# Edge stage of a two-layer graph network: the index columns are copied by GpSimd instead of ScalarE

## Chip, cores and metric

One core of one Trainium2 chip runs the whole program in a single launch. The metric is device time in microseconds; the kernel before is given as the median of three runs. A profile of one further execution stands beside it, and all durations below come from that execution.

## What is computed

The graph has 6250 nodes of 128 features and 200000 edges, sorted by destination. Two layers follow one another:

```python
h = relu(layernorm(x))
x = x + gcn(h)                 # two graph convolutions, 128 -> 64 -> 128, degree-normalised
h = relu(layernorm(x))
w = silu(edge_attr @ We1 + be1) @ We2 + be2    # 200000 edges, 64 -> 128 -> 128
m = w * (h[src] @ Wlin)                        # one row of a node table per edge
agg = segment_sum(m, dst)
x = x + h + silu(agg @ Wn1 + bn1) @ Wn2 + bn2
```

The change lies in the part from `w` to `agg`, called the edge stage here.

## The kernel before

**Stages.** The first 1519 us sort out the edges, build an adjacency matrix by blocks, do both graph convolutions by matmul, and write the table `lin_table` (`h @ Wlin`, one row of 512 bytes for each node) to HBM. The edge stage follows up to about 3500 us, and then a node MLP of 13 batches.

**Groups and turns.** The edge stage takes 1024 edges at a time: 196 groups (G) of 8 tiles (U) of 128 edges. Four groups (RING) make a turn; there are 49 turns. Each group of a turn has its own slot s of the ring: a slot of `gat` (the gathered rows), of `ea` (edge attributes) and of `idx` (source indices, 128 partitions x 8 columns). All indices lie ready in `idx_all`, one column for each tile.

**Who does what for group g.**
- SP loads the edge attributes (L471), and issues 18 single-row copies for each group from turn 2 on (`fetch_rows`, L382).
- TensorE transposes them (`turn_ea`), runs both layers of the edge network (`layer1` L1543, `layer2` L1550 and L1554), and sums the messages by destination with one-hot matrices (L1571).
- ScalarE (`edge_act`, L783) copies the transposed attributes out of PSUM (L786) and applies SiLU (L791). Then, for all turns but the last two, it loads 14 row addresses into registers (L386) and issues 14 single-row DMAs (L390). Together with SP's 18 these fetch 32 rows in each group, so that the eighth tile of a turn's last group needs no gather (slot 3 has 7 gathers in turns 1 to 47, and 3 in the last turn). Last in a group comes `after_gather` (L672): wait until slot s of the group before has been gathered, then copy the 8 index columns of the group four further on into `idx` (`next_idx`, L666), and count `lin.idx_ready` up by one.
- GpSimd (`gather_turn`, L583) waits for those indices (L585) and for the messages of the group that had the slot before (L586, `msg_ready`), steps a counter (L587), and issues 7 or 8 gathers, each an indirect DMA of 128 rows (L544). In all they are 1516. The instruction reads one column of `idx`.
- VectorE multiplies gathered rows and weights (`messages`, L1208, or L1202 and L1204 where a tile came by single rows), builds the one-hot matrices (L1212, L1242) and adds the sums (L1225).

**What sets the order.** Each engine works through its own queue in order; there is no planner. A wait holds everything behind it on that engine. In ScalarE's queue a group is: wait for the transposes, L786, wait for layer 1, L791 twice, L386, L390 x14, then `after_gather`. The gather of group g+4 can start when the message of group g has been made, so GpSimd can be up to three groups ahead of VectorE.

The index part of the kernel before is, on ScalarE and on GpSimd:

```python
def next_idx(ps, g, s):
    act.activation(idx[:, s, :], idx_all[:, bass.ds(g * U, U)], ACT.Copy).then_inc(ps.idx_ready, 1)
def after_gather(ps, it, s, less=0):
    act.wait_ge(ps.gathered[s], it * (16 * (U - less)) + 16 * U)
    next_idx(ps, (it + 1) * RING + s, s)
```

Of the kernel before, what the change touches and what calls it, by code (L numbers as in the profile page):

```python
# [29 lines left out]
U = Q * T  # L30
GE = P * U
G = -(-N_EDGES // GE)
RING = 4
# [17 lines left out]
ASIDE = U - 1  # L51
# [2 lines left out]
ACT_ROWS = P - SP_ROWS  # L54
ROW_BYTES = F * 4
LAST_TILES = -(-TAIL // P)
PARTS = 3
TW = PARTS * HID
EPS = 1e-5
# [6 lines left out]
def gnn_kernel(nc, x, src, dst, edge_attr, W1, b1, W2, b2, We1, be1, We2, be2, Wlin, Wn1, bn1, Wn2, bn2, out):  # L66
    ctx = ExitStack()
    with ctx:
        def sb(name, shape, dt):
            return ctx.enter_context(nc.sbuf_tensor(name, shape, dt))  # L70

        def sem(name):
            return ctx.enter_context(nc.semaphore(name))
# [4 lines left out]
        lin_table = nc.dram_tensor("lin_table", (NB * P, F), fp32, kind="Internal").ap()  # L78
# [8 lines left out]
        eps_col = sb("eps_col", [P, 1], fp32)  # L87
        ones3 = sb("ones3", [PARTS, P], bf16)
        zeros_b = sb("zeros_b", [P, P], bf16)
# [11 lines left out]
        bn2_all = sb("bn2_all", [P, F], fp32)  # L101
        be2_rows = sb("be2_rows", [PARTS, F], fp32)
        be2_hi = sb("be2_hi", [PARTS, F], bf16)
        be2_mid = sb("be2_mid", [PARTS, F], bf16)
        be2_lo = sb("be2_lo", [PARTS, F], bf16)
        be2_res = sb("be2_res", [PARTS, F], fp32)
# [45 lines left out]
        idx_all = sb("idx_all", [P, NC], int32)  # L152
# [33 lines left out]
        idx = sb("idx", [P, RING, U], int32)  # L186
        gat_w = part(shared2, 0, RING * U * F)
        gat = gat_w.rearrange("p (s u f) -> p s u f", s=RING, u=U)
# [144 lines left out]
        lin = Pass("lin")  # L333
# [17 lines left out]
        passed = sem("passed")  # L351
# [42 lines left out]
        def group_span(eng, regs, g):  # L394

            eng.load(regs, bounds[0:1, bass.ds(g * 2, 2)])
# [122 lines left out]
        @block.gpsimd  # L519
        def _(pool):  # L520
            pool.memset(raw_d[:, 1, :], PAD_DST).then_inc(raw_set, 1)

            pool.iota(raw_s[:, 1, :], pattern=[[1, GE]], base=0, channel_multiplier=0).then_inc(raw_set, 1)
            pool.memset(xr[:, NB - 1, :], 0.0).then_inc(raw_set, 1)
            pool.iota(iota_i[:, :], pattern=[[1, P]], base=0, channel_multiplier=0).then_inc(pool_consts, 1)
            pool.iota(base_i[:, :], pattern=[[-P, NB + 1]], base=0, channel_multiplier=0).then_inc(pool_consts, 1)
            pool.memset(ident[:, :], 0.0).then_inc(pool_consts, 1)
            pool.memset(ones3[:, :], 1.0).then_inc(pool_consts, 1)
            pool.memset(zeros_b[:, :], 0.0).then_inc(pool_consts, 1)
            pool.memset(eps_col[:, :], EPS).then_inc(pool_consts, 1)  # L530
            pool.iota(col_i[:, :], pattern=[[1, WC]], base=0, channel_multiplier=0).then_inc(pool_consts, 1)
            pool.memset(ones_col[:, :], 1.0).then_inc(pool_consts, 1)
            pool.memset(flip[:, :], 0.0).then_inc(pool_consts, 1)
            pool.memset(count_sb[:, 0:LOW], 0.0).then_inc(pool_consts, 1)
            pool.memset(count_sb[:, 2 * LOW:3 * LOW], 0.0).then_inc(pool_consts, 1)
            pool.wait_ge(pool_consts, N_POOL - 2)
            pool.affine_select(out=flip[:, :], in_=flip[:, :], compare_op=ALU.not_equal, fill=1.0, base=1 - P,
                               pattern=[[1, P]], channel_multiplier=1).then_inc(pool_consts, 1)
            pool.affine_select(out=ident[:, :], in_=ident[:, :], compare_op=ALU.not_equal, fill=1.0, base=0,
                               pattern=[[-1, P]], channel_multiplier=1).then_inc(pool_consts, 1)  # L540

            def gather(ps, table, dest, s, tiles=U):
                for j in range(tiles):
                    pool.indirect_dma_start(  # L544
                        out=dest(s, j), out_offset=None, in_=table,
                        in_offset=bass.IndirectOffsetOnAxis(ap=idx[:, s, j:j + 1], axis=0)).then_inc(ps.gathered[s], 16)

            def edge_pass(ps, table, dest, used, per):

                for s in range(RING):  # L550
                    pool.wait_ge(ps.idx_ready, s + 1)
                    gather(ps, table, dest, s)
                with pool.Fori(1, ITERS) as it:
                    for s in range(RING):
                        pool.wait_ge(ps.idx_ready, it * RING + (s + 1))
                        pool.wait_ge(used, (it * RING + (s - RING + 1)) * per)
                        pool.sem_inc(passed, 1)
                        gather(ps, table, dest, s)

            pool.wait_ge(over_ready, 1)  # L560
            over = pool.alloc_register("over_pool")
            pool.load(over, over_i[0:1, 0:1])
            with pool.If_ne(over, 0):
                for i in range(2):
                    pool.wait_ge(table_stored[i], 16)
                    edge_pass(gcn[i], gcn_table[i], lambda s, j: gat_b[:, s, j * TW:(j + 1) * TW], gcn[i].rows_used, 1)

            rows = lin_table.rearrange("(b p) c -> p b c", p=P)
            pool.sem_inc(rows_free, 1)
            with pool.Fori(0, BATCHES) as k:  # L570
                pool.wait_ge(ln2.out, k + 1)
                pool.sem_inc(passed, 1)
                pool.dma_start(rows[:, bass.ds(k * RB, RB), :], c1[:, 0:RB, :]).then_inc(ln2.stored, 16)  # L573
                pool.wait_ge(ln2.stored, k * 16 + 16)
                pool.sem_inc(rows_free, 1)
            pool.wait_ge(ln2.out, BATCHES + 1)
            pool.dma_start(rows[:, NB - 1:NB, :], c1[:, 0:1, :]).then_inc(ln2.stored, 16)
            pool.wait_ge(ln2.stored, 16 * (BATCHES + 1))

            def linear_rows(s, j):  # L580
                return gat[:, s, j, :]

            def gather_turn(it, tiles):  # L583
                for s in range(RING):
                    pool.wait_ge(lin.idx_ready, it * RING + (s + 1))  # L585
                    pool.wait_ge(msg_ready, (it * RING + (s - RING + 1)) * 2)  # L586
                    pool.sem_inc(passed, 1)  # L587
                    gather(lin, lin_table, linear_rows, s, tiles if s == RING - 1 else U)
            for s in range(RING):
                pool.wait_ge(lin.idx_ready, s + 1)  # L590
                gather(lin, lin_table, linear_rows, s)
            with pool.Fori(1, ITERS - 1) as it:
                gather_turn(it, ASIDE)
            gather_turn(ITERS - 1, LAST_TILES)


        @block.scalar
        def _(act):
# [66 lines left out]
            def next_idx(ps, g, s):  # L665
                act.activation(idx[:, s, :], idx_all[:, bass.ds(g * U, U)], ACT.Copy).then_inc(ps.idx_ready, 1)  # L666

            def first_idx(ps):
                for s in range(RING):
                    next_idx(ps, s, s)  # L670
# [5 lines that stand above are left out]
# [119 lines left out]
                        act.sem_inc(passed, 1)  # L795
                    fetch_rows(act, act_list, rows[0], rows[1], rows[2], SP_ROWS, ACT_ROWS // RING, act_rows_in)

            first_idx(lin)
            edge_act(0)
            act.wait_ge(lists_in, 32)  # L800
            act.activation(act_list, act_list, ACT.Copy, scale=float(ROW_BYTES)).then_inc(lists_ready, 1)
# [4 lines left out]
            def act_turn(it, par=None):  # L806
                for s in range(RING):
                    edge_act(it * RING + (s + 1), None if par is None else (it + 1, par, s))
                    after_gather(lin, it, s, 1 if s == RING - 1 else 0)
            act_turn(0, 1)  # L810
            with act.Fori(0, PICKS // 2) as i:
                act_turn(i * 2 + 1, 0)
                act_turn(i * 2 + 2, 1)
# [17 lines left out]
        def _(dve):  # L831
# [386 lines left out]
            def one_hots(g, s):  # L1218
                dve.wait_ge(next_hot, hots)
                dve.sem_inc(passed, 1)  # L1220
                compare(hot_f[s % 2], dst_f[:, bass.ds(g * U, U)]).then_inc(lin.hot, 1)
# [41 lines left out]
            for s in range(1, RING):  # L1263
                g = (ITERS - 1) * RING + s
                group_span(dve, span, g - 1)
                messages(g, ITERS, s, rows_of=LAST_TILES if s == RING - 1 else U)
                one_hots(g, s)
# [383 lines left out]
```

## Time and profile before

| | us |
|---|---|
| median of 3 runs | 3532.49 (3532.3 to 3537.48) |
| the profiled execution | 3531.68 |
| its span, first to last instruction | 3530.0 |
| busy: TensorE / VectorE / GpSimd / ScalarE | 2882.3 / 2119.1 / 1446.2 / 961.0 |
| edge stage: first gather starts | 1519.47 |
| edge stage: last gather starts | 3488.97 |

Busy time leaves out what an engine's sequencer does: register steps, waits, branches and the issuing of DMAs from SP and ScalarE. These appear as an engine's name with a q (ACTq, POOLq) in the chain of waits. An idle time with the releaser "issue" is one in which the engine waited for nothing that the profile shows. Line numbers are those of the kernel before.

### The profile page before, as it was taken

What the parts mean: (1) busy time and instruction counts of PE and PEld (TensorE: products, weight loads), DVE (VectorE), ACT (ScalarE), POOL (GpSimd) and SP (SyncE); (2) the same over time, 40 slices, a digit from 0 to 9 for tenths busy, and PEclk for the clock granted to TensorE, in tenths of its full rate; (3) what the DMA queues carried; (4) which work ended last, traced back from release to release, by engine and by line L of the source; (5) the groups of instructions that cost most, each with busy time, mean ns of one, the idle gap of its engine ahead of it and who ended that gap; (6) DMA issues with size and microseconds to landing.
All of it is one profiled execution on the core that took longest, in us unless ns stands there. A gap on an engine that the chain in (4) does not pass through costs nothing.

```text
span 3530.0 us, 82895 instructions
## 1 busy us (share of the span) xinstructions
PE 2882.3 (82%) x19882; PEld 2112.8 (60%) x19883; DVE 2119.1 (60%) x4806; ACT 961.0 (27%) x2058; POOL 1446.2 (41%) x1549
## 2 busy tenths in 40 slices
PE   5979999999999969977777777777777777777778
PEld 4742456777777769945555555555555555555556
DVE  7999999999999854444443443443443443443344
ACT  4110234455666511121211211212112111121122
POOL 0000000000000000067777777777677777777774
PEclk8989999999999989978888888888888888888889
DMA  2000011222222279733333333333333333333332
GB/s 61 0 0 1 38 58 76 88 92 111 111 111 111 111 280 352 294 81 82 81 78 82 81 75 79 78 76 76 77 78 75 79 78 76 79 78 75 79 76 74
DMA packets 289446, 325.50 MB, mean 92 GB/s; under 512 B 236303, under 2 KB 249640, under 8 KB 276606
## 3 DMA queue, kind: packets, MB, share of 16 engines
q1 hardware_dynamic: 234382, 218.90, 18.8%
q0 software_dynamic: 49504, 102.66, 11.0%
q14 instruction: 277, 2.27, 0.2%
q10 hardware_dynamic: 5264, 1.36, 0.2%
q8 instruction: 19, 0.31, 0.0%
HBM read 237.69 MB, written 85.09 MB: 91 GB/s over the span
## 4 chain that ended last, share of the span: by engine, by line
PE 45%; ACTq 25%; issue 18%; DVE 5%; ACT 4%; POOL 2%; DVEq 1%; DMA 0%; SPq 0%; POOLq 0%
ACTq L390 19%; PE pb L1395 9%; PE pa L1395 9%; PE pa L1543 9%; PE pc L1389 6%; ACTq L386 6%; PE pd L1389 5%; ACT shared L786 3%; PE pd L1353 3%; POOL shared L544 2%; PE pf L1355 1%; PE pb L1480 1%; DVE shared L1030 1%; DVE loop L1030 1%; PE pb L1554 1%
## 5 line engine op out<-in xcount | busy, mean ns | idle before, releaser
L544 POOL DMA_INDIRECT shared<-lin_table,idx x1516 | 1431.3, 944 | 540.7 <-issue 445.0
L1543 PE MATMUL pa<-shared,we_sb 64*128 64x512 f32 x784 | 306.2, 868 | 489.3 <-ACT shared L786 489.0
L573 POOL DMA_DIRECT2D lin_table<-c x12 | 9.2, 770 | 1497.2 <-issue 1307.2
L1225 DVE TENSOR_TENSOR agg<-agg,pf 128x128 f32 x98 | 28.2, 288 | 747.3 <-PE pf L1571 730.6
L1554 PE MATMUL pb<-we_sb,shared 128*128 128x128 f32 x3136 | 461.7, 291 | 0.0
L1554 PEld LDWEIGHTS pb<-we_sb,shared 128*128 128x128 f32 x3136 | 386.2, 194 | 90.4 <-issue 90.0
L1030 DVE TENSOR_SCALAR shared<-col_h,shared 128x784 bf16<-128x784 f16 x1092 | 402.7, 416 | 5.2 <-issue 4.4
L1543 PEld LDWEIGHTS pa<-shared,we_sb 64*128 64x128 f32 x784 | 76.5, 238 | 526.5 <-ACT shared L786 525.3
L666 ACT ACTIVATE idx<-idx_all 128x8 int32 (+1 forms) x196 | 40.5, 208 | 1153.3 <-issue 1153.3
L791 ACT ACTIVATE shared<-pa,be_col 128x512 f32<-128x512 f32 x392 | 248.2, 684 | 360.5 <-PE pa L1543 360.5
L1208 DVE TENSOR_TENSOR shared<-pb,shared 128x512 f32<-128x512 f32 x345 | 233.5, 686 | 159.3 <-DMA shared<-lin_table,idx 101.2
L1395 PE MATMUL pb<-shared,c 128*128 128x392 bf16 x1568 | 303.9, 329 | 1.6 <-DVE shared L1030 0.9
L1571 PEld LDWEIGHTS pf<-shared 128*128 128x128 f32 x1568 | 281.4, 277 | 2.9 <-DVE shared L1212 2.1
L1571 PE MATMUL pf<-shared 128*128 128x128 f32 x1568 | 281.3, 355 | 1.9 <-DVE shared L1212 1.9
L1389 PE MATMUL pc<-table_sb,shared 128*128 128x192 bf16 x2450 | 236.7, 248 | 33.8 <-DVE table_sb L975 33.2
L1389 PEld LDWEIGHTS pc<-table_sb,shared 128*128 128x128 bf16 x2450 | 225.8, 142 | 48.3 <-issue 34.2
L1212 DVE TENSOR_TENSOR shared<-pe_iota,dl_f 128x1024 f32<-128x1024 f32 x196 | 239.9, 1224 | 6.7
L1535 PEld LDWEIGHTS pd<-ident,shared 128*128 128x128 f32 x784 | 111.2, 179 | 216.0 <-issue 216.0
L697 ACT ACTIVATE shared<-pa 128x784 bf16<-128x784 f32 x196 | 161.2, 822 | 285.5 <-PE pa L1395 285.5
L1212 DVE TENSOR_TENSOR shared<-pe_iota,dst_f 128x1024 f32<-128x1024 f32 x196 | 237.8, 1213 | 0.0
L697 ACT ACTIVATE shared<-pb 128x784 bf16<-128x784 f32 x196 | 161.5, 824 | 268.7 <-PE pb L1395 268.7
L1389 PE MATMUL pd<-table_sb,shared 128*128 128x192 bf16 x2352 | 225.4, 246 | 0.0
(238 smaller groups left out, 4101.4 us busy)
## 6 DMA issues: line engine op xcount, KB each, us to landing
adjacency<-shared SPq DMA_DIRECT2D x49, 1568.0 KB, 5.6
shared<-adjacency SPq DMA_DIRECT2D x49, 1568.0 KB, 8.5
table_sb<-lin_table SPq DMA_DIRECT2D x3384, 0.5 KB
shared<-in_edge_attr_dram SPq DMA_DIRECT2D x195, 256.0 KB
table_sb<-lin_table ACTq DMA_DIRECT2D x2632, 0.5 KB
shared<-lin_table,idx POOLq DMA_INDIRECT x1516
lin_table<-c POOLq DMA_DIRECT2D x12, 256.0 KB, 6.8
out_dram<-xr SPq DMA_DIRECT2D x12, 256.0 KB
```

The costliest lines, as they stand in the source:

```text
L390: eng.dma_start(aside[par][row:row + 1, :].bitcast(uint8), lin_bytes[:, bass.ds(at, ROW_BYTES)]).then_inc(rows_in[par], 16)
L544: pool.indirect_dma_start(out=dest(s, j), out_offset=None, in_=table, in_offset=bass.IndirectOffsetOnAxis(ap=idx[:, s, j:j + 1], axis=0)). ...
L697: act.activation(adj[i][:, w * WC:(w + 1) * WC].rearrange("p (h c) -> p h c", h=2), win_ps[w % 2][:, :, 0:WC // 2], ACT.Copy, accum_out=co ...
L791: act.activation(act_t[:, h, :], pa[:, h, :], ACT.Silu, bias=be1_col[:, :]).then_inc(hid_act, 1)
L1030: return dve.tensor_scalar(to, col_h[:, :], keys[i][:, ahead:KC][:, bass.ds(tile, 1)], float(-WC * w), ALU.subtract, ALU.is_equal)
L1208: dve.tensor_tensor(msgs[s % 2][:, h, :, :], pb[:, h, :].rearrange("p (i f) -> p i f", f=F), rows[:, h, :, :], ALU.mult).then_inc(msg_read ...
L1212: return dve.tensor_tensor(to[:, :, :], iota_ps.rearrange("p (a d) -> p a d", a=1).to_broadcast([P, U, P]), bc(offsets, P), ALU.is_equal)
L1389: last = pe.matmul(bank[:, 0:TW], by_source[:, h, :], table_sb[:, h, :], start=(h == 0), stop=(h == NB - 1))
L1395: last = pe.matmul(ps[:, h, 0:WC // 2], lo, col[:, h * WC // 2:(h + 1) * WC // 2], start=first, stop=end)
L1543: pe.matmul(pa[:, h, :], we1_sb[half, :], ea_t[half, :], start=True, stop=True).then_inc(hid_mm, 1)
L1554: last = pe.matmul(pb[:, h, i * F:(i + 1) * F], act_t[:, h, i * P:(i + 1) * P], we2_sb[:, :], start=False, stop=(i == 3))
L1571: last = pe.matmul(lin_sums[s % 2], msgs[s % 2][:, h, i, :], hot_f[s % 2][:, 2 * i + h, :], start=(h == 0 and i == 0), stop=(h == 1 and i ...
```

## The change

The copies move to GpSimd, column by column. `column` copies one index column from `idx_all` into `idx`. `linear_gather` copies two columns ahead of a group's first gather; then for each gather it waits until the column it needs has been copied, copies the column two further on, and issues the gather. For the last two gathers of a group there is no column left, and a counter step (`passed`) stands in place of the copy. `lin.idx_ready` counts columns now and no longer groups. On ScalarE `first_idx(lin)` and the four `after_gather` of each turn go, with their waits for the gathers. The edge passes of the other branch, which this data doesn't take, keep theirs.

```diff
+TURN_TILES = RING * U - (U - ASIDE)
...
-            def linear_rows(s, j):
-                return gat[:, s, j, :]
+            def column(g, s, j):
+                pool.tensor_copy(idx[:, s, j:j + 1], idx_all[:, bass.ds(g * U + j, 1)]).then_inc(lin.idx_ready, 1)
+
+            def linear_gather(g, s, before, tiles=U):
+                column(g, s, 0)
+                column(g, s, 1)
+                for j in range(tiles):
+                    pool.wait_ge(lin.idx_ready, before + (j + 1))
+                    if j + 2 < tiles:
+                        column(g, s, j + 2)
+                    else:
+                        pool.sem_inc(passed, 1)
+                    pool.indirect_dma_start(
+                        out=gat[:, s, j, :], out_offset=None, in_=lin_table,
+                        in_offset=bass.IndirectOffsetOnAxis(ap=idx[:, s, j:j + 1], axis=0)).then_inc(lin.gathered[s], 16)
...
                 for s in range(RING):
-                    pool.wait_ge(lin.idx_ready, it * RING + (s + 1))
                     pool.wait_ge(msg_ready, (it * RING + (s - RING + 1)) * 2)
                     pool.sem_inc(passed, 1)
-                    gather(lin, lin_table, linear_rows, s, tiles if s == RING - 1 else U)
+                    linear_gather(it * RING + s, s, it * TURN_TILES + (RING * U - TURN_TILES + s * U), tiles if s == RING - 1 else U)
             for s in range(RING):
-                pool.wait_ge(lin.idx_ready, s + 1)
-                gather(lin, lin_table, linear_rows, s)
+                linear_gather(s, s, s * U)
...
-            first_idx(lin)
             edge_act(0)
...
                     edge_act(it * RING + (s + 1), None if par is None else (it + 1, par, s))
-                    after_gather(lin, it, s, 1 if s == RING - 1 else 0)
```

## Rows read from the trace of the kernel before

**Rows 1.** The page, span and busy time of each engine.
```profile
span 3530.0 us, 82895 instructions
PE 2882.3 (82%) x19882; PEld 2112.8 (60%) x19883; DVE 2119.1 (60%) x4806; ACT 961.0 (27%) x2058; POOL 1446.2 (41%) x1549
```

**Rows 2.** The page, the chain that ended last, by line.
```profile
ACTq L390 19%; PE pb L1395 9%; PE pa L1395 9%; PE pa L1543 9%; PE pc L1389 6%; ACTq L386 6%; PE pd L1389 5%; ACT shared L786 3%; PE pd L1353 3%; POOL shared L544 2%; PE pf L1355 1%; PE pb L1480 1%; DVE shared L1030 1%; DVE loop L1030 1%; PE pb L1554 1%
```

**Rows 3.** Timeline of GpSimd, early: start us, length us, instruction, idle before and releaser.
```profile
1559.55 0.94 POOL L544 DMA_INDIRECT shared<-lin_table,idx  x1 [0.30 <-issue]
...
1791.90 0.94 POOL L544 DMA_INDIRECT shared<-lin_table,idx  x1 [0.30 <-issue]
```

**Rows 4.** The same timeline: first gather, two turns later on, last gather.
```profile
1519.47 1.02 POOL L544 DMA_INDIRECT shared<-lin_table,idx  x1 [1.54 <-DMA lin_table<-c]
...
2394.44 0.94 POOL L544 DMA_INDIRECT shared<-lin_table,idx  x1 [3.63 <-DVE shared L1208]
...
2476.35 0.94 POOL L544 DMA_INDIRECT shared<-lin_table,idx  x1 [3.60 <-DVE shared L1208]
...
3488.97 0.94 POOL L544 DMA_INDIRECT shared<-lin_table,idx  x1 [0.30 <-issue]
```

**Rows 5.** Timeline of ScalarE: L786 of two groups that are eight groups apart.
```profile
2443.38 0.60 ACT L786 ACTIVATE shared<-pd 128x512 f32<-128x512 f32 x1
...
2525.25 0.60 ACT L786 ACTIVATE shared<-pd 128x512 f32<-128x512 f32 x1
```

**Rows 6.** Chain of waits, end of two groups on ScalarE: start us, us, what.
```profile
2432.56 0.21 ACTq L390
...
2432.80 0.04 ACTq L674
...
2433.12 0.60 ACT shared L786
...
2443.11 0.06 ACTq L666
...
2443.21 0.05 ACT idx L666
...
2443.38 0.61 ACT shared L786
```

**Rows 7.** The page, costliest groups: count | busy us, mean ns | idle before.
```profile
L544 POOL DMA_INDIRECT shared<-lin_table,idx x1516 | 1431.3, 944 | 540.7 <-issue 445.0
```

**Rows 8.** Instructions of L666: duration ns min/median/max, first and last start us.
```profile
L666 ACT ACTIVATE idx<-idx_all x196: 198/208/211, 1517.0 to 3471.6; 128x8 int32 x184, 128x8 int32<-128x8 int32 x12
```

**Rows 9.** Chain of waits, a group's border on GpSimd.
```profile
1602.03 0.94 POOL shared L544
...
1602.99 0.03 POOLq L585
...
1603.07 0.04 POOLq L586
...
1603.15 0.02 POOLq L587
...
1603.27 0.94 POOL shared L544
```

**Rows 10.** Timeline of GpSimd at the program's start: small instructions.
```profile
4.42 0.09 POOL L532 MEMSET ones_col<- 128x1 bf16 x1
4.45 0.19 POOL L533 MEMSET agg<- 128x128 f32 x1
4.59 0.14 POOL L534 MEMSET agg<- 98x64 f32 x1
...
4.98 0.29 POOL L537 TENSOR_SCALAR_AFFINE_SELECT agg<-agg 128x128 f32<-128x128 f32 x1 [0.16 <-POOL agg L535]
5.22 0.74 POOL L539 TENSOR_SCALAR_AFFINE_SELECT ident<-ident 128x128 f32<-128x128 f32 x1
```

**Rows 11.** Groups of instructions by line, 1560 to 3480 us.
```profile
L1242 DVE TENSOR_SCALAR dl_f<-dst_f,neg_base 128x8 f32 (+1 forms) x190 | 52.9, 278 | 0.0
```

## Prediction

> **What bounds the kernel now.** I read the page's busy times and its chain first. TensorE is busy most, but the chain names ScalarE's queue at L390 (single-row DMA issues) as the largest share, and GpSimd's gather L544 with 2% only [rows 1, 2]. Both belong to the edge stage, which fills the span from 1519 us on. So I asked which of the two sets its pace, and when.
>
> GpSimd's timeline answers for the beginning. From 1559.55 to 1791.90 us, six turns of 31 gathers, nothing else stands on the engine: 232.35 us / 186 = 1.249 us a gather, 0.944 of it busy and 0.30 a gap in which the engine waits for nothing that shows [rows 3]. A turn is 38.7 us and GpSimd is the limit. Later it is not: from the gather at 2394.44 to the one at 2476.35 two turns take 81.9 us, 41.0 a turn, and the first gather of each such pair waits some 3.6 us for the message of four groups earlier [rows 4]. What is slower there is ScalarE's queue: eight groups (two turns) from 2443.38 to 2525.25 us, again 81.9 us, with row issues at L390 right up to the next group's index copy [rows 5, 6]. In the first turns it lives on a lead, in the later ones GpSimd runs up to the end of its four-slot ring and then waits.
>
> How much does GpSimd wait in all? 1516 gathers [rows 7] at 1.249 are 1893 us; from the first start (1519.47) to the end of the last (3488.97 + 0.94) are 1970.4 [rows 4]. So GpSimd has **77 us of slack** in the edge stage. What follows the last gather, 40.1 us up to the span's 3530.0, needs its rows and then runs the node MLP; it moves with it. The profiled execution took 3531.7 us, 0.8 below the median of the runs, 3532.5. The sum goes against 3531.7.
>
> **What the change removes.** 196 index copies of ScalarE (0.208 us each) with their waits for the gathered slot [rows 8]. In ScalarE's own chain they stand between the last row issue and L786: 0.32 us with the L674 step (2432.80 to 2433.12), of which about 0.2 goes; 0.27 without it (2443.11 to 2443.38), of which 0.11 goes, as the steps of L784 and L785 stay [rows 6]. Mean 0.155 x 188 groups of the turns with row issues (47 turns) = 29 us, if ScalarE stays the limit. GpSimd no longer waits for them either; that is part of the 77 us. No DMA is added or moved: the gathers, the row issues and SP's queue are as before.
>
> **What it adds.** 1516 copies of one column, 128x1 int32, on GpSimd, each with a column address that needs a register step, and a wait with a register value ahead of each gather. The trace has no copy on GpSimd, so I bound it.
>
> First, the sequencer. At a group's border it runs three steps (L585 to L587) only after the gather has ended: end 1602.97, first step 1602.99, next 1603.07, next 1603.15, next gather 1603.27 [rows 9]. So a step costs 0.08 us, and 0.12 us passes from the last one to the gather. The border gap is 0.30, the same as inside a group: something else of a gather lasts that long too, and small steps fit beside it. A column copy with its register step I take at 0.11: the step's 0.08 and the 0.03 after which one small instruction of GpSimd follows another [rows 10]; ScalarE's copy has 0.10 from its step (2443.11) to the engine's start (2443.21) [rows 6].
>
> At the **first gather of a group** three columns stand in a row behind the wait for the message: copy 0, copy 1, the wait's value (0.08), copy 2. The index wait of L585 goes, the new one comes behind the border's steps, so the gap grows by at most 3 x 0.11 + 0.08 = 0.41 us. x196 = **80 us**. Copy 0 has 0.2 us to finish before its wait is looked at, so I add no stall.
>
> The **gathers inside a group** with a copy ahead (five in a group of eight, four in one of seven, none in the last one of three: 148 x 5 + 47 x 4 = 928): 0.02 after the end, a wait value 0.08, a copy 0.11, then 0.12 to the gather, 0.33 against 0.30 today. That is 0.03 if the copy itself hides in the gap. If the engine is free for it only when the 0.30 is up, the copy's own time is added: the nearest row is a memset of the same shape, 0.09 us [rows 10]. I take the middle, 0.06, since the copy is pushed some 0.2 us after the end and so half of it can lie in the gap: 928 x 0.06 = **56 us**. The last two gathers of each group have a wait and a step in place of a copy, as the border has now: nothing, hidden in the 0.30.
>
> Sum on GpSimd: 80 + 56 = 136 us. Its turn becomes 38.7 + 136 x 31/1516 = 41.5 us, above the 41.0 less 4 x 0.155 = 40.4 that ScalarE's queue then needs: GpSimd is the limit throughout, the 77 us of waits are gone, and ScalarE's relief is hidden behind the gathers. 3531.7 - 77 + 136 = **3591 us**, 1.7% more.
>
> **Bounds.** From below: copies and steps free on GpSimd, ScalarE's 29 us gained, 3503; a few more if the waits it loses let it lead further, 3500. From above: a copy that reads costs more than a memset. The affine select (128x128, reads SBUF) takes 0.24 us from start to start, a 128x128 memset 0.14, a 128x1 memset 0.03 (4.42 to 4.45) [rows 10]; taking the 0.11 of a memset's 127 columns (0.14 less 0.03, rounded) off the select leaves 0.13 for one column with a read. Put in series that is 928 x 0.13 = 121, and 196 x (0.41 + 2 x 0.13) = 131 at the borders, 252 us: 3707. Below zero on GpSimd there is nothing: no gather does less work.
>
> A row against a rule. The memset's recorded 0.09 us is three times the distance to the next start, 0.03 [rows 10]. The Trainium skill (Perfetto Trace Analysis, GPSIMD Engine Instruction) says to time GpSimd instructions by the spacing of their starts and not by the duration shown. By that the serial copy would be 0.03 and the inner term 0.03 x 928 = 28 in place of 56, 3563 in all. Against it, the same skill (GPSIMD Engine Reference, Performance pitfalls for Q7 kernels) counts some 102 cycles for each small read command, which by its 1.2 GHz is an estimate of 0.085 us that no memset here has: 0.12 in series, 0.12 x 928 = 111 for the inner term, 3646 in all. No row here shows a GpSimd read so small.
>
> **Rivals.**
> (A) *Faster: the sequencer works ahead.* If GpSimd's queue takes the steps and copies while a gather runs, or within its 0.30 gap, the copies cost nothing. ScalarE then stays the limit and its 29 us come off: 3503 us. For it: three steps at the border cost nothing today [rows 9]. Against it: they start only behind the gather's end. It decides below 40.4 - 38.7 = 1.7 us a turn, 0.055 us a gather, and ends in no change where the added GpSimd time reaches 77 us.
> (B) *Much slower: a copy has a gap of its own.* If an instruction between gathers waits out a gap of 0.30 before or behind it as a gather does, 0.39 x 1516 = 591, about 4046 us. For it: the 0.30 gap is there without a cause that shows. Against it: the small memsets follow one another in 0.03 us [rows 10].
> (C) *Slower: VectorE in the way.* GpSimd reads SBUF beside VectorE now. The step at L1242 works from SBUF to SBUF, 190 x 0.278 = 53 us in the stage [rows 11]; were each to hold a copy for its whole length, 3591 + 53 = 3644. It needs a copy to meet it every time, so I hold it for partial at most. The Trainium skill (SBUF — State Buffer, Who interferes with whom) names tensor_scalar among the operations that can lock the ports shared with GpSimd for a whole instruction.
> (D) *The copies are removed but not missed.* ScalarE stops copying and GpSimd pays about its slack, 70 to 84 us added: within 0.2% of today.
>
> **How the numbers follow.** 0.2% (7 us) is about what a measurement of this kernel can tell from no change. My case (3560 to 3640) 0.48, A 0.24, D 0.07, C or a slow read (3640 to 3707) 0.13, B and all beyond 3707 0.08. Hence faster 0.24, no change 0.07, slower 0.69. The range takes in all but B: 3500 to 3707. Slower cases alone: 3545 to 3707.
>
> **What would show it.** Right: GpSimd's gap before a group's first gather near 0.7 us, inside near 0.36 with a copy and 0.30 without; no wait for L1208 left; a turn near 41.5 us all through; the messages 2 to 3 us behind their gathers; ScalarE idle ahead of L786. Wrong: gaps still at 0.30 and the 3.6 us waits still there (A); gaps of 0.6 and more inside a group (B); gaps long only where L1242 runs (C).

## Result and the profile after

The changed kernel takes 3671.41 us (median of 8 runs, 3668.97 to 3673.08) against 3532.60 for the kernel before (8 runs): ratio 1.0389, 95% interval 1.0378 to 1.0401. It is slower by 139 us. 59 were forecast: the side was right, the size was not.

The page of the changed kernel: span, busy times and the chain by line.

```profile
span 3670.0 us, 87102 instructions
PE 2969.8 (81%) x19882; PEld 2164.8 (59%) x19883; DVE 2096.3 (57%) x4806; ACT 929.9 (25%) x1862; POOL 1749.3 (48%) x3065
...
POOL shared L593 26%; PE pb L1405 9%; PE pa L1405 8%; POOL idx L582 8%; PE pc L1399 5%; PE pd L1399 5%; PE pd L1363 3%; POOLq L582 2%; PE pf L1365 1%; PE pb L1490 1%; DVE shared L1040 1%; DVE loop L1040 1%; POOLq L588 0%; PE pa L1483 0%; DVEq L1040 0%
```

The chain has changed hands: ScalarE's row issues led it [rows 2], now it is the gathers (L593 here) and the column copies (L582). The waits of the edge stage say the same (engine, line, waited for: us in total, times, longest).

```profile
DVE shared L1218 <- DMA shared<-lin_table,idx: 1255.1, 191, 8.0
...
POOL shared L593 <- POOL idx L582: 235.6, 1070, 0.5
```

VectorE now waits for the gathered rows in nearly every group, and GpSimd waits for no message any more: the 3.6 us waits of [rows 4] are gone. GpSimd is the limit from the first turn to the last. Its timeline, around the border between two turns and at the first gather of two turns that lie 36 turns apart:

```profile
1645.42 0.97 POOL L593 DMA_INDIRECT shared<-lin_table,idx  x1 [0.15 <-POOL idx L582]
1646.69 0.95 POOL L593 DMA_INDIRECT shared<-lin_table,idx  x1 [0.30 <-issue]
1647.95 0.94 POOL L593 DMA_INDIRECT shared<-lin_table,idx  x1 [0.30 <-issue]
1648.90 0.55 POOL L582 COPY idx<-idx_all 128x1 int32 x3
1649.96 0.96 POOL L593 DMA_INDIRECT shared<-lin_table,idx  x1 [0.51 <-POOL idx L582]
1650.92 0.20 POOL L582 COPY idx<-idx_all 128x1 int32 x1
1651.28 0.96 POOL L593 DMA_INDIRECT shared<-lin_table,idx  x1 [0.15 <-POOL idx L582]
1652.25 0.19 POOL L582 COPY idx<-idx_all 128x1 int32 x1
1652.60 0.97 POOL L593 DMA_INDIRECT shared<-lin_table,idx  x1 [0.15 <-POOL idx L582]
...
1779.70 0.96 POOL L593 DMA_INDIRECT shared<-lin_table,idx  x1 [0.51 <-POOL idx L582]
...
3336.66 0.97 POOL L593 DMA_INDIRECT shared<-lin_table,idx  x1 [0.51 <-POOL idx L582]
```

Read the starts. Inside a group two gathers with a copy between them lie 1.32 us apart (1649.96, 1651.28, 1652.60), 0.07 more than in [rows 3]. Two without lie 1.26 apart (1646.69, 1647.95). Across the border it is 2.01 (1647.95 to 1649.96), 0.76 more. A turn takes (3336.66 - 1779.70) / 36 = 43.25 us in place of 38.7. Over all starts of the trace a gather with a copy ahead takes 0.077 more than 1.249 on average, a gather without one 0.01. Of the 4.5, 19 inner copies make 1.5 and the eight gathers without a copy 0.1, so 3.0 are left for four borders, 0.75 each. Hence the account, where the other 392 gathers are those inside a group without a copy:

| term on GpSimd | forecast | measured |
|---|---|---|
| 928 gathers with a copy ahead | 0.06 each, 56 us | 0.077 each, 71 us |
| the borders of groups | 0.41 each, 80 us | 0.75 each in the loop, 142 us in all |
| the other 392 gathers | nothing | 0.01 each, 4 us |
| waits that go | -77 us | -77 us |
| sum | +59 us | +140 us |

The border makes 62 of the 81 us of error, the copies inside a group 15. Its chain of waits shows what is late there, and what isn't elsewhere:

```profile
1645.42 0.47 POOL shared L593
...
1646.30 0.02 POOLq L600
...
1646.38 0.05 POOLq L582
...
1646.62 0.04 POOLq L588
...
1646.69 0.95 POOL shared L593
...
1648.90 0.32 POOL idx L582 x2
1649.22 0.04 issue
1649.26 0.19 POOL idx L582
1649.45 0.29 issue
1649.74 0.03 POOLq L588
...
1649.96 0.48 POOL shared L593
```

The steps of the coming border (L600, L582 twice, L588) run at 1646.30 to 1646.66, two gathers ahead of it. Then the sequencer stands at the wait for copy 0, which the engine reaches at 1648.90 only, when the last gather has ended. After the third copy has ended (1649.45) GpSimd stays idle for another 0.5 us, where behind a copy inside a group it is 0.15.

The same run-ahead was in the trace of before. The first gather of turn 2's second group is the 72nd (32 of turn 0, 31 of turn 1, 8 of a group), and the timeline of before has it here:

```profile
1608.27 0.94 POOL L544 DMA_INDIRECT shared<-lin_table,idx  x1 [0.30 <-issue]
```

The steps of [rows 9] stand at 1602.99 to 1603.15, four gathers ahead of it. They are not the steps of a border that the engine has just reached.

**Theory** from here on: a column copy between gathers costs the engine 0.07 us. A border costs more because the sequencer, which otherwise has the next gathers ready in advance, is stopped by the wait for copy 0 and then needs its time for the next gather while the engine idles. **Rivals:** the price belongs to the copies in a row; it belongs to the border itself; any copy stops the sequencer; the waits cost and the copies are free; ScalarE's relief hides part of it.

### The profile page after: what moved, and what is told of

Read it like the earlier page. It is cut to its first block, busy times and chain, and to the rows that moved or that the text cites. A ratio compares the mean times of both kernels' runs of the same rounds, so it can differ in the third digit from the quotient of the medians.

```text
span 3670.0 us, 87102 instructions
## 1 busy us (share of the span) xinstructions
PE 2969.8 (81%) x19882; PEld 2164.8 (59%) x19883; DVE 2096.3 (57%) x4806; ACT 929.9 (25%) x1862; POOL 1749.3 (48%) x3065
## 4 chain that ended last, share of the span: by engine, by line
PE 34%; POOL 34%; issue 23%; DVE 4%; POOLq 2%; DVEq 1%; DMA 0%; ACT 0%; SPq 0%; ACTq 0%
POOL shared L593 26%; PE pb L1405 9%; PE pa L1405 8%; POOL idx L582 8%; PE pc L1399 5%; PE pd L1399 5%; PE pd L1363 3%; POOLq L582 2%; PE pf L1365 1%; PE pb L1490 1%; DVE shared L1040 1%; DVE loop L1040 1%; POOLq L588 0%; PE pa L1483 0%; DVEq L1040 0%
## 5 line engine op out<-in xcount | busy, mean ns | idle before, releaser
L593 POOL DMA_INDIRECT shared<-lin_table,idx x1516 | 1455.5, 960 | 363.4 <-POOL idx L582 237.0
L1218 DVE TENSOR_TENSOR shared<-pb,shared 128x512 f32<-128x512 f32 x345 | 224.4, 686 | 1285.1 <-DMA shared<-lin_table,idx 1283.8
L1564 PE MATMUL pb<-we_sb,shared 128*128 128x128 f32 x3136 | 569.2, 337 | 0.0
L1564 PEld LDWEIGHTS pb<-we_sb,shared 128*128 128x128 f32 x3136 | 481.3, 235 | 112.2 <-issue 111.7
L1560 PE MATMUL pb<-be_parts,ones 3*128 3x512 bf16 x392 | 170.8, 436 | 324.9 <-DVE shared L1218 324.5
L798 ACT ACTIVATE shared<-pd 128x512 f32<-128x512 f32 x196 | 117.0, 597 | 1224.7 <-issue 1222.7
L582 POOL COPY idx<-idx_all 128x1 int32 (+1 forms) x1516 | 280.4, 194 | 14.6 <-DMA lin_table<-c 1.3
L1560 PEld LDWEIGHTS pb<-be_parts,ones 3*128 3x128 bf16 x392 | 36.2, 92 | 384.6 <-issue 362.2
L1581 PE MATMUL pf<-shared 128*128 128x128 f32 x1568 | 245.2, 323 | 1.9 <-DVE shared L1222 1.9
L1581 PEld LDWEIGHTS pf<-shared 128*128 128x128 f32 x1568 | 242.9, 244 | 3.1 <-DVE shared L1222 2.8
```

The costliest lines, as they stand in the source:

```text
L582: pool.tensor_copy(idx[:, s, j:j + 1], idx_all[:, bass.ds(g * U + j, 1)]).then_inc(lin.idx_ready, 1)
L593: pool.indirect_dma_start(out=gat[:, s, j, :], out_offset=None, in_=lin_table, in_offset=bass.IndirectOffsetOnAxis(ap=idx[:, s, j:j + 1], ...
L1218: dve.tensor_tensor(msgs[s % 2][:, h, :, :], pb[:, h, :].rearrange("p (i f) -> p i f", f=F), rows[:, h, :, :], ALU.mult).then_inc(msg_read ...
L1560: pe.matmul(pb[:, h, :], ones3[:, :], be2_parts[:, :, :].rearrange("p i f -> p (i f)"), start=True, stop=False)
L1564: last = pe.matmul(pb[:, h, i * F:(i + 1) * F], act_t[:, h, i * P:(i + 1) * P], we2_sb[:, :], start=False, stop=(i == 3))
L1581: last = pe.matmul(lin_sums[s % 2], msgs[s % 2][:, h, i, :], hot_f[s % 2][:, 2 * i + h, :], start=(h == 0 and i == 0), stop=(h == 1 and i ...
```

## Experiments

Each time is compared with the kernel before on the same chip; its median there was 3530.65 us for the first four, 3532.68 for the next two, 3529.71 for the last three.

**1. Columns 0 and 1 copied a group ahead.** In the changed kernel the two counter steps at a group's end become the next group's first copies.

```diff
-                column(g, s, 0)
-                column(g, s, 1)
...
+                    if j + 2 == tiles and used is not None:
+                        pool.wait_ge(lin.gathered[to], used)
...
-                    else:
-                        pool.sem_inc(passed, 1)
+                    elif following is not None:
+                        column(following, to, j + 2 - tiles)
```

> The changed kernel, with columns 0 and 1 of the next group copied ahead of the last two gathers of this group (behind a wait for that slot's gathers of a turn ago). Still 1516 copies and all waits. Theory (a copy costs a gather 0.07 us; the other 0.6 to 0.7 us at a border is the stop of GpSimd's sequencer, which waits for copy 0 behind the last gather and so cannot prepare the next one meanwhile): the border goes from 1.98 to 1.32 us from start to start, 1516 x 0.07 = 106 us on GpSimd, 3532 - 77 + 106 = 3561 us. Rival (the border is dear because it is a border: message wait and turn bookkeeping): border stays near 2 us, 3671 us.

Measured: 3575.81 us, ratio 1.0130 (1.0113 to 1.0147). From its timeline, a stretch that is longer than a group:

```profile
2510.34 0.97 POOL L597 DMA_INDIRECT shared<-lin_table,idx  x1 [0.15 <-POOL idx L582]
2511.31 0.19 POOL L582 COPY idx<-idx_all 128x1 int32 x1
2511.66 0.97 POOL L597 DMA_INDIRECT shared<-lin_table,idx  x1 [0.15 <-POOL idx L582]
...
2522.26 0.97 POOL L597 DMA_INDIRECT shared<-lin_table,idx  x1 [0.15 <-POOL idx L582]
```

Nine spacings in 11.92 us, 1.324 each, with a border among them: border and inside are alike. 96 of the 139 us are gone, with the same 1516 copies and the same number of waits for them. The border as such is not dear. The time is 15 us above what was expected. In the profiled execution, which was 6 us below the median, the spacings are 0.078 longer than 1.249 on average, 118 us in all in place of 106; what else the median holds was not followed up.

**2. One copy for a whole group, a group ahead; and 3. one copy for a whole group, at the border.** Both let GpSimd copy 128x8 in one instruction, 196 in all, and ScalarE nothing. They differ in where the copy stands and how soon it is waited for.

```diff
# 2, ahead of the third gather, for the next group
+                    if j == AT and following is not None:
...
+                        next_columns(following, to)
# 3, behind the message wait, for this group
+                pool.tensor_copy(idx[:, s, :], idx_all[:, bass.ds(g * U, U)]).then_inc(lin.idx_ready, 1)
+                pool.wait_ge(lin.idx_ready, g + 1)
```

> GpSimd copies, but a whole group (128x8) in one instruction, ahead of the third gather of the group before: 196 copies, each waited for six gathers later. ScalarE copies nothing. Theory: 196 x 0.07 = 14 us on GpSimd, well under its 77 us of slack, so ScalarE's queue is the limit, relieved by some 29 us: 3503 us. Rival (any copy of GpSimd between gathers stops its sequencer, wherever the wait for it stands): 196 x 0.7 = 137 us, 3532 - 77 + 137 = 3592 us.

> As the one before, but each group's copy stands at its border, behind the message wait, and is waited for at once: 196 copies, 196 stops. Theory: a stop costs 0.6 us besides the copy's 0.07, so the border is near 1.9 us and the sum 196 x 0.67 = 131 us, 3532 - 77 + 131 = 3586 us. Rival (the border's price is that of three copies in a row on the engine, no stop): one copy, 196 x 0.07 to 0.25 = 14 to 49 us, below the slack: ScalarE's limit, 3503 us.

Measured: 3515.95 us ahead, ratio 0.9960 (0.9946 to 0.9974), 13 us above what was expected, and 3595.81 us at the border, ratio 1.0186 (1.0169 to 1.0203), 10 us above. 80 us lie between them, with the same copies. The chain of waits of number 3 at a border:

```profile
2519.51 0.95 POOL shared L589
2520.46 0.21 POOL idx L585
2520.67 0.02 issue
2520.69 0.02 POOLq L587
2520.71 0.76 issue
2521.47 0.96 POOL shared L589
```

One copy, then its wait is met (2520.69), then 0.76 us of nothing until the gather. In the timeline of number 2 the gather behind the copy starts after 0.16:

```profile
1749.51 0.94 POOL L597 DMA_INDIRECT shared<-lin_table,idx  x1 [0.30 <-issue]
1750.45 0.20 POOL L587 COPY idx<-idx_all 128x8 int32 x1
1750.82 0.98 POOL L597 DMA_INDIRECT shared<-lin_table,idx  x1 [0.16 <-POOL idx L587]
1752.10 0.95 POOL L597 DMA_INDIRECT shared<-lin_table,idx  x1 [0.31 <-issue]
```

So at this border it is not the copy: it is the stop. The 128x8 copy costs 0.06 at its own gather (1.31) and 0.03 at the next (1.28). The border of number 3 takes 1.96 (2519.51 to 2521.47), so its stop costs some 0.6 beside the copy. No row shows what is done in the 0.76 us; it is called preparation here. Number 2 beats both kernels, the kernel before by 0.4%.

The row of copies has a share, and the changed kernel shows how large it is. Its first turn stands ahead of the loop, with constants as column addresses and wait values: the first register step of a copy (L582) comes at 1559.8. A border in it:

```profile
1529.71 0.94 POOL L593 DMA_INDIRECT shared<-lin_table,idx  x1 [0.30 <-issue]
1530.66 0.44 POOL L582 COPY idx<-idx_all 128x1 int32<-128x1 int32 x3
1531.24 0.97 POOL L593 DMA_INDIRECT shared<-lin_table,idx  x1
```

The same three copies in a row, with the same wait for copy 0, take 1.53 from start to start, 0.28 more than a plain gather. So do all seven borders outside the loop (1.53 to 1.54, first and last turn); the 188 in the loop take 1.99 on average. In the trace's records the wait for copy 0 hangs on the third copy in the first turn, and on the register step ahead of it in the loop (1649.13), which is the sequencer's own. In number 3 it hangs on a counter step of the sequencer (L587 above), in the first turn as well, and there its border is as dear as later although nothing needs a register step:

```profile
1529.95 0.95 POOL L589 DMA_INDIRECT shared<-lin_table,idx  x1 [0.30 <-issue]
...
1531.91 0.97 POOL L589 DMA_INDIRECT shared<-lin_table,idx  x1 [0.81 <-POOL idx L585]
```

So of the 0.75 at a border of the changed kernel, 0.28 belong to the row of three copies and the other 0.46 or so to the stop. A wait that an instruction of the engine carries did not stop the sequencer; one that the sequencer has to take itself did.

**4. No index copies at all.** After the first four groups nobody copies; the gathers read the same indices again, so the wrong rows are multiplied.

```diff
-                    pool.wait_ge(lin.idx_ready, before + (j + 1))
-                    if j + 2 < tiles:
-                        column(g, s, j + 2)
```

> No index copies by any engine after the first four groups: the gathers of each slot read the first group's indices again, so the wrong rows come, in the same number and size. Theory: GpSimd's gathers at 1.249 us with slack, ScalarE's queue the limit with its copies gone: 3503 us, a turn near 40.4 us. Rival (ScalarE's copies were not on its path, or VectorE or TensorE set the later turns): 3532 us, a turn of 41.0 us.

Measured: 3515.35 us, ratio 0.9953 (0.9936 to 0.9969). With the row issues as they are, this is what the gathers cost without any copy, and number 2 reaches it. ScalarE's relief is worth some 15 us, not the 29 expected for both. Where a group's issues end directly ahead of L786, the 0.32 us of [rows 6] is 0.16 in number 2 (chain of waits, L813 and L814 are the steps that stay, L815 is L786):

```profile
2645.87 0.04 ACTq L813
...
2645.94 0.04 ACTq L814
...
2646.03 0.60 ACT shared L815
```

Yet from turn 14 to turn 46 ScalarE's turn shrinks by 0.32 us only (40.96 to 40.64, starts of L786 and L815), about half of the forecast's 4 x 0.155 = 0.62; why was not settled.

**5. A spare copy ahead of each gather of the kernel before.** ScalarE keeps its copies; GpSimd copies one column into a tile that no one reads.

```diff
+                    pool.tensor_copy(spare[:, s, j:j + 1], idx_all[:, bass.ds(g * U + j, 1)]).then_inc(spare_ready, 1)
```

> The kernel before, ScalarE's copies kept, with a one-column copy into a spare tile ahead of each of GpSimd's 1516 gathers. Nothing waits for a copy until four groups later, so no wait is ever late. Theory: 0.07 us each on GpSimd, 1516 x 0.07 = 106 us against 77 of slack: 3532 - 77 + 106 = 3561 us, starts 1.32 us apart, border and inside alike. Rival (the copies themselves hide in the gap of 0.30; only the waits for them cost): 3532 us, starts 1.25 us apart in the early turns.

Measured: 3566.50 us, ratio 1.0104 (1.0087 to 1.0121). The copies do not hide in the 0.30 gap, with no wait near them. From the timeline:

```profile
2511.33 0.96 POOL L585 DMA_INDIRECT shared<-lin_table,idx  x1 [0.15 <-issue]
2512.29 0.20 POOL L584 COPY spare<-idx_all 128x1 int32 x1
2512.65 0.97 POOL L585 DMA_INDIRECT shared<-lin_table,idx  x1 [0.15 <-issue]
```

1.32 from start to start again: the gap behind the gather is gone, a copy of 0.20 stands there, and 0.15 follow it.

**6. The changed kernel, with ScalarE still copying** into a spare tile, its waits for the gathered slots included.

```diff
+                    act.wait_ge(lin.gathered[s], it * (16 * (U - less)) + 16 * U)
+                    act.activation(spare[:, s, :], idx_all[:, bass.ds(((it + 1) * RING + s) * U, U)], ACT.Copy)
```

> The changed kernel, with ScalarE still waiting for each gathered slot and copying its 8 columns, into a spare tile that nobody reads. Theory: GpSimd is the limit throughout, ScalarE's relief is hidden: 3671 us, no change. Rival (ScalarE's relief is part of the 3671, so the copies on GpSimd cost more than the sum of its gaps shows): up to 29 us more, 3700 us.

Measured: 3673.58 us (3669.86 to 3676.21), ratio 1.0402 (1.0385 to 1.0419), against the changed kernel's 3671.41 (3668.97 to 3673.08). The ranges overlap: of ScalarE's relief no more than a few us can be in its time.

**7. The group's copy one gather ahead of the border**, not six.

```diff
-                    if j == AT and following is not None:
+                    if j == tiles - 1 and following is not None:
```

> As the kernel with one copy per group ahead, but the copy stands ahead of the last gather of the group before, so that one gather, not six, lies between it and the border where it is waited for. Theory (a stop exposes the 0.77 us that the sequencer needs from its release to the start of the next gather; one gather of 0.97 us running meanwhile covers it): border at 1.25 us, 3516 us as with six. Rival (a stop has a fixed price at the border, whatever still runs): border near 1.9 us, 3590 us.

Measured: 3515.00 us, ratio 0.9958 (0.9941 to 0.9975). The timeline at such a border:

```profile
1754.33 0.94 POOL L595 DMA_INDIRECT shared<-lin_table,idx  x1 [0.30 <-issue]
1755.28 0.20 POOL L585 COPY idx<-idx_all 128x8 int32 x1
1755.64 0.97 POOL L595 DMA_INDIRECT shared<-lin_table,idx  x1 [0.16 <-POOL idx L585]
1756.91 0.95 POOL L595 DMA_INDIRECT shared<-lin_table,idx  x1 [0.31 <-issue]
```

The wait at the border (1756.91) is for the copy at 1755.28, and the gather behind it comes after 1.27, which is no more than the 1.28 behind the next gather in number 2: one gather between them covers the 0.76 us. The price has no fixed place; it is what no running gather covers.

**8 and 9. Who sets the later turns?** In the version of number 2 and in the kernel before, ScalarE issues 12 single rows in each group in place of 14, SP 20 in place of 18.

```diff
-SP_ROWS = 72
+SP_ROWS = 80
```

> The kernel with one copy per group ahead, and the single rows split 80 to SP and 48 to ScalarE in place of 72 and 56: ScalarE issues 12 rows in each group, not 14. Theory (ScalarE's queue sets its 40.6 us a turn): 2 x 0.30 x 4 = 2.4 us less a turn, then GpSimd is the limit with 38.7 + 4 x 0.09 = 39.1 us a turn, 3532 - 77 + 18 = 3473 us. Rival (VectorE, TensorE or the landing of the rows sets it): 3516 us.

> The kernel before with the rows split 80 and 48 alone. Theory (its 77 us of GpSimd's waits come from ScalarE's queue): 41.0 - 2.4 = 38.6 us a turn on ScalarE, as long as GpSimd's 38.7, so most of the 77 us goes: 3455 to 3480 us. Rival: 3532 us.

Measured: 3468.86 us, ratio 0.9829 (0.9813 to 0.9846), and 3450.69 us, ratio 0.9775 (0.9759 to 0.9792), 4 us below the expected range. The gathers in both traces, 8 and then 9 (busy, mean ns, idle before and what ended it):

```profile
L597 POOL DMA_INDIRECT shared<-lin_table,idx x1516 | 1436.6, 948 | 435.4 <-issue 402.8 <-POOL idx L587 28.2 <-DVE shared L1235 4.4
```

```profile
L544 POOL DMA_INDIRECT shared<-lin_table,idx x1516 | 1430.5, 944 | 463.9 <-issue 455.7 <-ACT idx L666 3.7 <-DVE shared L1208 3.0
```

Of the waits of [rows 7] only the gaps of 0.30 are left. The 77 us came from ScalarE's row issues, and two rows a group moved to SP were enough to free them. With GpSimd the limit, its own copies stand in the time: the version with them is 18 us slower, 196 x 0.09. The best version measured leaves the copies on ScalarE.

## Why the prediction missed

- **What bounds the kernel**: right. GpSimd early, ScalarE's queue later, 77 us of waits (numbers 8 and 9).
- **"It runs three steps only after the gather has ended"**: this reading of [rows 9] failed. The steps belonged to a border four gathers later. That they cost nothing was put down to a gap beside which they fit; they cost nothing because the sequencer is far ahead. All sums of steps of 0.08 and 0.11 rested on it.
- **The border, "Copy 0 has 0.2 us to finish before its wait is looked at, so I add no stall"**: this is the step that failed, a stall put at nothing. A border measured 0.75 and not 0.41. The wait is looked at early, stops the sequencer until the engine has come to copy 0, and the next gather's preparation (0.76 us in number 3) is left uncovered (numbers 1, 3 and 7). The three copies in a row were even over-priced: without the stop they cost 0.28, in the first turn.
- **Inside a group**: 0.06 taken, 0.077 measured, and it was luck that they lie so close: the 0.06 was the middle of two sums of steps, while the copy's price is the engine's (number 5).
- **The last two gathers of a group cost nothing**: nearly right. The first of them lies 1.27 us behind the one before (1645.42 to 1646.69), as the gather behind a copy is itself longer, 0.97.
- **The row against the rule**: the copies are recorded 0.19 us long. The first three of the stage, in one row of the timeline, `1519.91 0.43`, start some (0.43 - 0.19) / 2 = 0.12 apart, and between gathers a copy costs 0.077. The Trainium skill (Perfetto Trace Analysis, GPSIMD Engine Instruction) advises to time GpSimd instructions by the spacing of their starts and not by the recorded duration, and this trace agrees: 0.12 apart against 0.19 recorded. The prediction's estimate of 0.12 with a read command of the Trainium skill (GPSIMD Engine Reference, Performance pitfalls for Q7 kernels) comes out near the 0.12 of copies in a row and is too dear for the 0.077 between gathers; no row here shows the read command itself.
- **Rivals**: A was half seen: the sequencer does work ahead, but a copy still takes engine time, and the wait undoes the working ahead at each border. B (0.39 a copy) did not happen. C did not show: in the whole trace no copy is longer than 0.25 us at a median of 0.19.
- **ScalarE's 29 us**: 15 by number 4, and at most a few us of it in the changed kernel (number 6).

## What to carry to other kernels

When an engine's steps cost nothing, find out how far ahead of the engine they ran before taking them as a price list: count which instruction they belong to. A wait on an engine's own result was cheap here if one long instruction lay between the two, or if an instruction of the engine carried the wait; it cost the preparation of the next gather if the sequencer itself had to stand at it. So copy ahead across the border of a group, not only inside it. Before work is moved to an engine, ask how much slack it has and what gave it that slack: here a change of two rows a group was worth five times the copies that were moved.

## What the hardware showed unexpectedly

- GpSimd's sequencer ran four gathers ahead of its engine (1602.99 against 1608.27), and a gather that it could not prepare in advance started 0.76 us after its release (number 3).
- Three copies in a row with a wait for the first of them cost 0.28 us where the third copy carried the wait, and 0.75 where a step of the sequencer did (changed kernel, first turn and loop).
- A copy of one column and one of eight cost about the same between gathers: 0.077 us (changed kernel) and 0.09 us (number 8). The gather behind a copy was recorded 0.97 us long, and 0.944 otherwise.
- The gap of 0.30 us behind a gather is no room for a copy: it became 0.35 (copy and what follows it), and the gather longer.
